# Neighbour sums of a graph kernel: overflow matrices issued between cell matrices, nine load buffers, round ends in two parts

## The edit

Overflow loads and cell loads take turns: 30 pairs of one cell load and one overflow load, then the 20 cell loads that are left. The cell sums have PSUM banks of their own and a table CELL of their own, folded as they are taken; the overflow sums go to a table that GpSimd sets to zero. There are nine load buffers instead of four, used in the order of the loads across the rounds, and two copies of the split rows. The end of a round is done for chunks 0 to 15 while the last cell loads are still multiplied (transposes after cell load 35, the weights after 37), and for chunks 16 to 24 behind them. The next round's first cell load needs only the front chunks' rows. ScalarE's copies and square roots follow the same two parts.

```diff
-GROUPS, ADDS = NBS + OVB * BT // 4, NC + OVB * BT // 4
-TURNS = (NBS + OVB) // 4
+OVG = OVB * BT // 4
+RING = 9
+ITEMS = [x for t in range(OVB) for x in (("cell", t), ("over", t))] + [("cell", t) for t in range(OVB, NBS)]
+PARTS = (slice(0, 16), slice(16, NC))
+ADVANCE, FORM = 35, 37
...
-        mring = ohf_.bitcast(BF).rearrange("p (r t n) -> p r t n", r=4, n=P)
-        hsp = V3f.bitcast(BF)[:, 0:NC * 3 * D]
-        hspv = hsp.rearrange("p (c k d) -> p c k d", k=3, d=D)
+        mring = [u.bitcast(BF).rearrange("p (t n) -> p t n", n=P) for u in
+                 [ohf_[:, k * 1024:(k + 1) * 1024] for k in range(4)] + [V3f[:, 2400:3424], OHXf[:, 6400:7424]]
+                 + [OHXf[:, k * 1024:(k + 1) * 1024] for k in range(3)]]
+        hsp = [u.bitcast(BF)[:, 0:NC * 3 * D] for u in (V3f, arena2[:, 0:2400])]
+        hspv = [u.rearrange("p (c k d) -> p c k d", k=3, d=D) for u in hsp]
...
+        CELL = area(3).rearrange("p (c d) -> p c d", d=D)
...
-            for r in range(3):
...
+            sp.wait_ge(S["rmm"], NG)
+            sp.wait_ge(S["mmm"], NU)
+            for k in range(3 * len(ITEMS)):
+                r, (what, at_) = k // len(ITEMS), ITEMS[k % len(ITEMS)]
+                if k == RING - 3:
+                    sp.wait_ge(S["lin"], 4)
+                if k >= RING:
+                    r0, (what0, at0) = (k - RING) // len(ITEMS), ITEMS[(k - RING) % len(ITEMS)]
+                    if what0 == "cell":
+                        sp.wait_ge(S["hmm"], r0 * NBS + at0 + 1)
                     else:
-                        sp.wait_ge(S["cmm"], r * GROUPS + a.g - 3)
...
+                        sp.wait_ge(S["osum"], r0 * OVG + (at0 + 1) * (BT // 4))
+                n, first = (BT, CELLS + at_ * BT) if what == "over" else (NC - HB, at_ // 2 * NC + HB) if at_ % 2 else (HB, at_ // 2 * NC)
+                sp.dma_start(mring[k % RING][:, 0:n, :], mt[:, first:first + n, :]).then_inc(S[f"ml{k % RING}"], 16)
...
+            for r in range(3):
+                if r == 0:
+                    gp.wait_ge(S["ev"], 4)
+                else:
+                    gp.wait_ge(S["osr"], 2 * r)
+                gp.memset(SUM3, 0.0).then_inc(S["zos"], 1)
...
+            def split_high(w, cs):
+                link(V.tensor_copy(hspv[w][:, cs, 0, :], Hn[:, cs, :]))
+                link(V.tensor_tensor(SQ[:, cs], Hn[:, cs, :], hspv[w][:, cs, 0, :], ALU.subtract))
+            def split_low(w, cs):
+                link(V.tensor_copy(hspv[w][:, cs, 1, :], SQ[:, cs]))
+                V.tensor_tensor(hspv[w][:, cs, 2, :], SQ[:, cs], hspv[w][:, cs, 1, :], ALU.subtract).then_inc(S["tsrc"], 1)
             norm(Hn[:], X[:])
-            split_rows()
+            split_high(0, slice(0, NC))
+            split_low(0, slice(0, NC))
+            def chunk_bank(c):
+                return (accw, pu)[c % 2][:, 0:3 * D]
+            front, rear = PARTS
             for r in range(3):
                 link(V.tensor_copy(CAT[:, :, 0:D], Hn[:]))
-                def take_chunk(a):
...
+                v.wait_ge(S["zos"], r + 1)
+                def take_chunk(c):
+                    v.wait_ge(S["hmm"], r * NBS + 2 * c + 2)
+                    V.tensor_reduce(CELL[:, c, :], chunk_bank(c).rearrange("p (k d) -> p d k", k=3), AX, ALU.add).then_inc(S["ctk"], 1)
+                def add_group(t):
                     chunks = nc.values_load_multi_w_load_instructions(
-                        itab[0:1, bass.ds(a.g * (BT // 4), BT // 4)], engines=[mybir.EngineType.DVE], min_val=0, max_val=NC - 1,
+                        itab[0:1, t * (BT // 4):(t + 1) * (BT // 4)], engines=[mybir.EngineType.DVE], min_val=0, max_val=NC - 1,
                         skip_runtime_bounds_check_because="the table is capped at the last chunk")[1]
                     for g in range(BT // 4):
-                        done = a.g * (BT // 4) + g
+                        done = r * OVG + t * (BT // 4) + g
                         o = SUM3[:, bass.ds(chunks[g] * (3 * D), 3 * D)]
-                        v.wait_ge(S["cmm"], r * GROUPS + NBS + done + 1)
...
+                        v.wait_ge(S["osum"], done + 1)
+                        after(v, S["oadd"], done)
+                        V.tensor_tensor(o, o, group_sum(g), ALU.add).then_inc(S["oadd"], 1)
+                def over_sums(cs):
+                    V.tensor_reduce(XC[:, cs], SUM3[:, cs.start * 3 * D:cs.stop * 3 * D].rearrange("p (c k d) -> p c d k", k=3, d=D), AX, ALU.add
+                                    ).then_inc(S["osr"], 1)
+                def means(cs, taken):
+                    v.wait_ge(S["ctk"], r * NC + taken)
+                    link(V.tensor_tensor(XC[:, cs], XC[:, cs], CELL[:, cs], ALU.add))
+                    link(V.tensor_tensor(CAT[:, cs, D:2 * D], XC[:, cs], over(invdeg, cs), ALU.mult))
+                    if r == 2:
+                        link(V.tensor_tensor(CAT[:, cs, D:2 * D], CAT[:, cs, D:2 * D], Hn[:, cs, :], ALU.subtract))
+                    V.memset(vdum[:, 0:1], 0.0).then_inc(S["ev"], 1)
+                def layer(cs, lins):
+                    v.wait_ge(S["lin"], 5 + 2 * r + lins)
+                    added = NBW[r][:, cs] if r < 2 else bias[:, 3, :].unsqueeze(1).to_broadcast([P, cs.stop - cs.start, D])
+                    link(V.tensor_tensor(XC[:, cs], acc_n[:, cs], added, ALU.add))
+                    if r == 0:
+                        link(V.tensor_scalar(Hn[:, cs, :], XC[:, cs], 0.0, None, ALU.max))
+                    elif r == 1:
+                        link(V.tensor_scalar(XC[:, cs], XC[:, cs], 0.0, None, ALU.max))
+                    else:
+                        link(V.tensor_tensor(XC[:, cs], XC[:, cs], over(hasin, cs), ALU.mult))
+                def onto_x(cs):
+                    link(V.tensor_tensor(X[:, cs, :], X[:, cs, :], XC[:, cs], ALU.add))
+                def positive(cs):
+                    link(V.tensor_scalar(Hn[:, cs, :], XC[:, cs], 0.0, None, ALU.max))
+                for what, at_ in ITEMS[0:2 * OVB]:
+                    if what == "over":
+                        add_group(at_)
+                    elif at_ % 2:
+                        take_chunk(at_ // 2)
+                for c in range(OVB // 2, front.stop):
+                    take_chunk(c)
+                v.wait_ge(S["oadd"], (r + 1) * OVG)
+                over_sums(front)
+                v.wait_ge(S["osr"], 2 * r + 1)
+                means(front, front.stop)
+                for c in range(front.stop, (FORM + 1) // 2):
+                    take_chunk(c)
+                over_sums(rear)
+                layer(front, 1)
+                late = iter(range((FORM + 1) // 2, NC))
+                take_chunk(next(late))
                 if r == 0:
-                    link(V.tensor_scalar(Hn[:], XC, 0.0, None, ALU.max))
-                    split_rows()
-                    continue
+                    split_high(1, front)
+                    take_chunk(next(late))
+                    split_low(1, front)
+                else:
+                    onto_x(front)
+                    take_chunk(next(late))
+                    centred(X[:, front, :], front)
+                    take_chunk(next(late))
+                    variance(front)
+                    take_chunk(next(late))
+                    scaled(front)
+                    take_chunk(next(late))
+                    positive(front)
+                for c in late:
+                    take_chunk(c)
+                v.wait_ge(S["osr"], 2 * r + 2)
+                means(rear, NC)
                 if r == 1:
-                    link(V.tensor_scalar(XC, XC, 0.0, None, ALU.max))
...
+                    split_high(0, front)
+                    split_low(0, front)
+                elif r == 2:
+                    V.memset(vdum[:, 1:2], 0.0).then_inc(S["ev"], 1)
+                layer(rear, 2)
+                if r:
+                    onto_x(rear)
+                    centred(X[:, rear, :], rear)
+                    variance(rear)
+                    scaled(rear)
+                    positive(rear)
+                if r < 2:
+                    split_high(1 - r, rear)
+                    split_low(1 - r, rear)
...
+            batches = [range(cs.start // 4, -(-cs.stop // 4)) for cs in PARTS]
+            def chunk_bank(c):
+                return (accw, pu)[c % 2][:, 0:3 * D]
             for r in range(3):
-                pe.wait_ge(S["tsrc"], 3 + r)
...
+                rows_of = hsp[r % 2]
+                def cell_sums(slot, at_):
+                    c, half = at_ // 2, at_ % 2
                     if not half:
-                        after(pe, S["cadd"], r * ADDS + a.i * 2 + a.t // 2 - 1)
+                        after(pe, S["ctk"], r * NC + c - 1)
                     for k in range(NC - HB if half else HB):
                         j = half * HB + k
-                        last = nc.tensor.matmul(group_sum(a.t // 2), mring[:, a.t % 4, k, :], hsp[:, j * (3 * D):(j + 1) * (3 * D)],
```

(184 more changed lines are left out.)

16 lines of the change are left out of this document (removed).

## The computation

```python
# layer 2, twice
nbr_x = segment_sum(h[src], dst) * inv_deg
z = concatenate([h, nbr_x, nbr_r], axis=1)
h = relu(z @ W + b)
# then x = x + h; h = relu(layernorm(x))
# layer 3: x = concatenate([local, nbr - local]) @ W + b, summed by tgt over cnt;
# then x = x + layer 3; h = relu(layernorm(x)), and the last attention layer
```

## Baseline

| what | value |
|---|---|
| measured time, median of 3 | 5727.77 us (5726.18 to 5731.23) |
| span of the profiled execution | 5715.9 us |
| the profiled execution's busy shares | PE 44%, DVE 70%, ACT 22%, POOL 63% |
| first cell product of rounds 1, 2, 3 (line 2061) | 3664.8, 3863.0, 4075.3 us |
| first overflow product of round 1 (line 2077) | 3736.1 us |
| last overflow product of round 3 | 4244.1 us |
| last product after the rounds ends (line 1885) | 4297.6 us |
| loads of the rounds: overflow, cells of 13, cells of 12 | 90 of 512 KB, 75 of 416 KB, 75 of 384 KB |

### Its profile

How to read it: one execution, slowest core, us unless ns; L and a number is a source line. 1 busy time by engine, 2 the same in 40 slices (tenths; PEclk the granted TensorE clock), 3 DMA queues, 4 the chain that set the end, 5 groups by cost and what they waited for, 6 DMA issues and landing times.

```text
span 5715.9 us, 52243 instructions
## 1 busy us (share of the span) xinstructions
PE 2493.8 (44%) x13082; PEld 1693.4 (30%) x13082; DVE 4017.7 (70%) x7011; ACT 1267.7 (22%) x4428; POOL 3584.8 (63%) x3760
## 2 busy tenths in 40 slices
PE   1796101102221333333233355467652776777744
PEld 0571000001121222323232345345541332323323
DVE  9778888887875777878787786343342667767656
ACT  0000000000000111111111111000002777777741
POOL 2777777777777777777777774200006777777730
PEclk6555555555555555555555555799886888888876
DMA  6212121212222233333333332357531232323320
GB/s 243 57 54 57 48 56 48 75 33 60 52 65 58 67 80 85 78 80 79 80 79 81 85 87 58 118 157 218 169 110 29 82 85 76 91 76 83 83 88 25
DMA packets 392355, 476.99 MB, mean 83 GB/s; under 512 B 216403, under 2 KB 252309, under 8 KB 384966
## 3 DMA queue, kind: packets, MB, share of 16 engines
q1 hardware_dynamic: 136550, 279.94, 15.0%
q0 software_dynamic: 114832, 133.36, 11.5%
q10 hardware_dynamic: 140752, 61.28, 3.8%
HBM read 295.04 MB, written 179.24 MB: 83 GB/s over the span
## 4 chain that ended last, share of the span: by engine, by line
POOL 51%; issue 21%; DVE 15%; PE 6%; DMA 6%; DVEq 0%; ACT 0%; POOLq 0%; SPq 0%; ACTq 0%
POOL arena L786 36%; POOL rec_dram L743 12%; DVE OHX L1485 2%; DMA oh<-mt_dram 2%; DVE arena L1682 2%; PE acc L2077 1%; PE acc L2061 1%; DMA V<-in_edge_attr_dram 1%; DMA rec_dram<-V,rowst 1%; POOL own_dram L763 1%; DVE oh L1495 1%; DVE V L1527 1%; DVE arena L1507 1%; DVE arena L1511 1%; DVE sc L1512 1%
## 5 line engine op out<-in xcount | busy, mean ns | idle before, releaser
L786 POOL DMA_INDIRECT arena<-tab_dram,jst x2592 | 2519.5, 972 | 778.3 <-issue 775.0
L743 POOL DMA_INDIRECT rec_dram<-V,rowst x784 | 836.8, 1067 | 232.0 <-issue 222.7
L736 POOL TENSOR_TENSOR pdum<-pdum 128x1 f32<-128x1 f32 x197 | 53.2, 270 | 934.8 <-DVE arena L1710 683.9
L2012 PE MATMUL pw<-OHX 128*128 128x128 bf16 x1632 | 209.8, 309 | 787.3 <-DVE OHX L1485 786.0
L2020 PE MATMUL acc<-arena,oh 128*128 128x64 f32 x1952 | 424.3, 418 | 253.0 <-DVE oh L1495 253.0
L2020 PEld LDWEIGHTS acc<-arena,oh 128*128 128x128 f32 x1952 | 414.4, 328 | 267.4 <-issue 267.4
L958 ACT ACTIVATE arena<-arena,ew 128x64 f32<-128x64 f32 x1728 | 417.8, 333 | 34.4 <-PE acc L2096 34.4
L958 ACT ACTIVATE OHX<-arena,ew 128x64 f32<-128x64 f32 x1728 | 418.1, 333 | 2.5
L2096 PE MATMUL acc<-OHX,ident 128*128 128x512 f32 x432 | 254.5, 755 | 371.7 <-ACT OHX L958 371.7
L2012 PEld LDWEIGHTS pw<-OHX 128*128 128x128 bf16 x1632 | 156.2, 140 | 838.4 <-DVE OHX L1485 838.4
L1507 DVE TENSOR_TENSOR arena<-arena,pt 128x1024 f32<-128x1024 f32 x108 | 131.8, 1221 | 379.3 <-DMA arena<-tab_dram,jst 377.1
(11 more groups left out here) (538 smaller groups left out, 6030.3 us busy)
## 6 DMA issues: line engine op xcount, KB each, us to landing
oh<-mt_dram SPq DMA_DIRECT2D x90, 512.0 KB, 3.6
arena<-tab_dram,jst POOLq DMA_INDIRECT x2592, 2.5
arena<-rec_dram SPq DMA_DIRECT2D x122, 288.0 KB, 3.6
mt_dram<-oh ACTq DMA_DIRECT2D x272, 128.0 KB, 1.7
oh<-mt_dram SPq DMA_DIRECT2D x75, 416.0 KB, 4.1
oh<-mt_dram SPq DMA_DIRECT2D x75, 384.0 KB, 4.0
rows_dram<-V SPq DMA_DIRECT2D x27, 1056.0 KB, 4.0
rows_dram<-arena SPq DMA_DIRECT2D x27, 1056.0 KB
```

The lines of the kernel that those rows point to most:

```text
L743: gp.indirect_dma_start(rec[:, :], bass.IndirectOffsetOnAxis(ap=rowst[:, q, k:k + 1], axis=0), recst[:, q, k, :], None).then_inc(S[f"scat{ ...
L786: gp.indirect_dma_start(hd.G[:, a.r, j, :], None, table[:, :], row_of(jst[:, a.r, j:j + 1])).then_inc(S[f"{x}g{a.r}"], 16)
L2012: last = nc.tensor.matmul(unit_bank(c.slot)[:, k // 2 * P:(k // 2 + 1) * P], mones[c.slot][:, 0, k, :], mones[c.slot][:, 1, k, :], start=k ...
```

## Expected

TensorE bounds the pairs: 129 us a round, plus 26 us cell loads and 7 us front chunks; 162 x 3 + 44 = 530 against 633 us, plus 3 us first load, about 106 us less: 5620 us, range 5580 to 5660.

## On the chip

The edit saved 3.1% of the run time.

The changed kernel takes 5546.9 us (5544.1 to 5550.8) against 5728.1 us, a ratio of 0.9688 with an interval of 0.9677 to 0.970: 181 us less, where 106 us were forecast and the range began at 5580 us.

A forecast was written before the change was run, and what follows sets the result against it.

The forecast's parts named there:

- The direction and the place: Whole kernel: faster with chance 0.94; the three rounds fall from 633 to 530 us, all on the path, about 106 us go.
- the term for a pair of loads: One overflow plus one cell load on TensorE: 3.28 us plus 1.26 us less hidden gap, expected 4.3 us.
- the gap: In each overflow turn: 1.03 us, read as the fetch of 16 chunk numbers into registers, on both engines in step.
- 0.93 MB a pair at 306 GB/s: Loads of a pair: need only 3.1 us against the pair's 4.3 us, so TensorE bounds the pairs.
- The ends: Rear ends of the three rounds, with 9 of 25 chunks: about 10, 15 and 19 us, 44 us in the sum.
- The way to a slower kernel: Pairs: microsecond stalls at product changes, register fetches hide nothing; pair 6.6 us, time about 5830 us; chance of slower 0.04.

## Looking back

### Why the prediction was wrong

**The direction and the place were right.** The kernel was forecast to be faster because overflow and cell products no longer wait in turn, one group for its loads and the other for a gap, and because the round ends overlap with products. The forecast was 5620 us, the measured time 5546.9 us. All of the gain does lie in the three rounds: by the traces 633 us before and 460 us after, while the rest of the kernel took some 6 us more.

**The step that failed is the term for a pair of loads.** It was put at 4.3 us: an overflow turn of 3.28 us, plus 1.26 us of cell products, less what hides of the gap. So the sum let only about 0.2 us hide, and gave no reason for that size. Measured: 3.4 us, so about 1.1 us hide, and the 30 pairs of a round take 101, 100 and 100 us instead of 129 us. The sum treated the 2.2 us in which an overflow load's 16 products are shown running as time of the array, and added the cells to it. It is the time in which TensorE's program hands them over, each with an address from a register, and the 1.03 us gap is the fetch of the 16 numbers by the same program. Both together are the old turn of 3.28 us, and the 12 or 13 cell products of a pair, whose addresses are fixed, add only about 0.1 us to it: they run on the array while the program is busy. With the fetch moved ahead of the cell products, the gap of 0.9 us reappeared there, the 16 overflow products took 1.5 us instead of 2.2 us, and the pair stayed at 3.42 us. With the fetch done once a round, a pair took 2.4 us and the changed kernel 5473.6 instead of 5546.9 us. The gap had been read as a fetch on TensorE and VectorE in step; it was TensorE's alone. With only TensorE's fetch done once a round, the kernel before took 5644.5 instead of 5725.3 us.

The Trainium skill fits this: its page "TensorE: Matmul & The Clock Gate", section "Architectural detail: the array is 16× 32×32, not 1× 128×128", states that TensorE has a queue of 64 entries, and its section "Step-by-step: what each phase is for" that the sequencer takes up the next instruction as soon as it has committed one to the engine. The trace agrees with the second: products that had been queued behind others ran at 1.5 us for 16, products that were taken up as they came at 2.2 us. No run here measures the depth.

**The main cause of the measured gain is the order of issue, overflow and cell loads in turns.** With all else of the change kept and only the order put back (30 cell loads, then 30 overflow loads, then 20 cell loads) the kernel took 5630.0 us: 83 of the 181 us. In that order the 30 cell loads cost 33.6 us and an overflow load 3.2 us; in turns, at 3.4 us a pair, the cells nearly vanish in the overflow's time.

**The nine buffers were left without a price of their own and are worth 53 us.** With four, the changed kernel took 5600.1 us and the 30 pairs of round 1 114.4 instead of 101.4 us. The prediction compared 0.93 MB a pair at 306 GB/s with the pair's time and found room. But 306 GB/s was what four buffers drew, not a limit of the memory: with nine, and pairs shortened to 2.4 us by fetching the chunk numbers once a round, the loads moved 404 GB/s.

**The ends: the direction was right, the sizes were off.** They were put at 10, 15 and 19 us and took 12, 20 and 32 us by the traces. The 19 us are 9/25 of the 53 us of before. But the third end closes with transposes and weights for the last attention stage, and these are still done for all 25 chunks behind the rear part (the chain of waits of the kernel after, then of the kernel before):

```profile
4101.44 3.95 PE acc L1993 x18
4112.09 1.93 PE pt L1983 x8
4114.68 7.00 PE acc L1993 x32
4121.68 1.86 PE pt L1983 x8
4124.35 4.04 PE acc L1993 x18
```

```profile
4283.42 5.39 PE pt L1875 x24
4289.63 8.01 PE acc L1885 x50
```

From 4112.1 us on they take 16.3 us, and before they took 14.2 us. Ahead of them TensorE stands idle for 5.01 us in the timeline of the kernel after, until ScalarE has copied the first transposes; ScalarE does the square root of the rear part first:

```profile
4105.17 1.91 PE L1983 MATMUL pt<-ident,Hn 128*64 128x128 f32 x8
4111.36 0.21 ACT L864 ACTIVATE st<-st 128x9 f32<-128x9 f32 x1 [9.98 <-DVE st L1018]
4111.48 1.04 ACT L858 COPY arena<-pt 64x512 f32<-64x512 f32 x2
4112.09 1.92 PE L1983 MATMUL pt<-ident,Hn 128*64 128x128 f32 x8 [5.01 <-ACT arena L858]
```

TensorE's clock adds to it. From 4101.4 to 4129.0 us the granted clock was 0.50, which is 1.2 GHz, and the 18 products of the rear weights took 3.95 us there; in the second end they took 4.12 us at 0.50, in the first 2.23 us at 0.99. With the front part put back behind the last cell product the kernel took 5571.0 us, so its early place is worth 24 us. The three parts undone one at a time add up to 160 of the 181 us, which is no exact split, as they act on each other; what the ends in two parts, the loads that start before the rounds or the loads written out instead of looped are worth was not tried alone.

**The way to a slower kernel did not come.** It was that each change between cell and overflow products adds a stall of a microsecond. In the timeline of the kernel after, overflow products start 0.09 us behind the cell products (cells to 3703.41 us, overflow from 3703.50 us), and TensorE is busy for 34.7 of 36 us of the pairs.

### What to carry to other kernels

Before adding the durations of two groups of products on TensorE, ask whether the longer one is bound by the array or by the program that feeds it: 137 ns a product with register addresses beside 89 ns for the same shape with fixed addresses, and an idle gap in each turn, point to the program. Then products with fixed addresses can be set among the others almost for nothing, and the next gain is in fewer fetches, not in hiding them: here 73 us more lie in the fetch alone, by a run that leaves out the other loads' chunk numbers. A load rate measured with a few buffers in a ring is the rate of that ring; take it as a limit only if more buffers do not raise it.

### What the runs showed of the hardware that was not expected

A fetch of 16 numbers into TensorE's registers costs its program about 1 us, and it can stand in the view as a wait for another engine: the gap of 1.03 us was put down to VectorE's additions, and it fell to 0.18 us when TensorE's own fetch was done once a round.

With the fetch done once a round, loads of 384 to 512 KB from device memory into nine buffers moved 404 GB/s over 35 us on this one core at a DMA share of 1.03, where four buffers had shown 306 GB/s at a DMA share of 0.94. The Trainium skill's page "DMA: Bandwidth & Descriptors", section "Where 436 GB/s comes from", puts the ceiling of the ports into SBUF at about 435 GB/s; the 404 GB/s lie below it, and the share of 0.94 was no sign that it was near. The same section lets the memory's share for one core, about 358 GB/s, bind loads of this kind; the 404 GB/s lie above that, and the measurement decides.
